# Two pairs of score banks and an earlier spread in one attention layer, sums one unit later in both

**Profile.** How to read it: one execution, slowest core, us unless ns; L and a number is a source line. 1 busy time by engine, 2 the same in 40 slices (tenths; PEclk the granted TensorE clock), 3 DMA queues, 4 the chain that set the end, 5 groups by cost and what they waited for, 6 DMA issues and landing times. The chain is left out here.

```text
span 7766.1 us, 126354 instructions
## 1 busy us (share of the span) xinstructions
PE 4874.0 (63%) x25890; PEld 3139.6 (40%) x25891; DVE 4598.6 (59%) x11835; ACT 3400.3 (44%) x10561; POOL 4865.1 (63%) x5473
## 2 busy tenths in 40 slices
PE   2000025555578888878888855556555688888887
PEld 1000015444456666656666633333333233333334
DVE  7333324343365555555555567777777788888885
ACT  1000014444422222222222237776776588778884
POOL 5777777777747777547777636555552655555550
PEclk9555556666689999989999969898898799999999
DMA  6111124444446666446666423333231322222220
GB/s 227 51 32 32 32 80 144 146 146 146 137 138 180 178 178 180 135 125 179 179 178 180 139 61 95 85 85 85 82 87 47 81 75 76 75 75 75 76 75 16
DMA packets 439741, 853.45 MB, mean 110 GB/s; under 512 B 114818, under 2 KB 174758, under 8 KB 438342
## 3 DMA queue, kind: packets, MB, share of 16 engines
q0 software_dynamic: 184768, 416.45, 20.0%
q1 hardware_dynamic: 250566, 418.57, 17.2%
q10 hardware_dynamic: 4032, 15.08, 0.5%
HBM read 704.40 MB, written 145.25 MB: 109 GB/s over the span
## 5 line engine op out<-in xcount | busy, mean ns | idle before, releaser
L1751 POOL DMA_INDIRECT rows<-t_both,src x1664 | 1614.8, 970 | 1015.5 <-ACT wr L1841 591.6
L625 POOL DMA_INDIRECT rows<-t_mlp,src x1664 | 1577.7, 948 | 721.7 <-issue 390.3
L2044 DVE TENSOR_REDUCE tmax<-vb 128x4 f32<-128x1024 f32 x832 | 1016.1, 1221 | 419.9 <-PE vb L1922 286.8
L926 ACT ACTIVATE h<-hs 128x512 f32<-128x512 f32 x832 | 524.9, 631 | 1571.8 <-DVE hs L993 1391.3
L993 DVE TENSOR_TENSOR hs<-pp,rows 128x512 f32<-128x512 f32 x832 | 574.7, 691 | 976.7 <-DMA rows<-t_mlp,src 926.4
L1841 ACT ACTIVATE wr<-rows,w 128x128 f32<-128x128 f32 x3328 | 994.9, 400 | 0.4 <-ACT w L1826 0.4
L1921 PE MATMUL vb<-masked,away 128*128 128x512 bf16 x1664 | 689.3, 414 | 465.6 <-DVE tmax L2044 307.1
L1899 PE MATMUL pa<-wr,oh 128*128 128x512 f32 x1664 | 890.1, 652 | 104.1 <-ACT wr L1841 103.1
L517 POOL DMA_INDIRECT sorted_records<-rec,idx x782 | 762.7, 975 | 305.8 <-issue 237.9
L625 POOL DMA_INDIRECT rows<-t_rel,hw x832 | 786.9, 946 | 260.3 <-issue 229.0
L937 PE MATMUL pa<-h,oh 128*128 128x257 f32 x3328 | 883.8, 389 | 5.2 <-ACT h L926 5.2
(11 more groups left out here) (307 smaller groups left out, 7241.8 us busy)
## 6 DMA issues: line engine op xcount, KB each, us to landing
oht<-turned_onehots SPq DMA_DIRECT2D x416, 256.0 KB, 2.9
at<-attr_t SPq DMA_DIRECT2D x416, 156.0 KB
oh<-onehots SPq DMA_DIRECT2D x208, 256.0 KB, 2.8
at<-attr_t SPq DMA_DIRECT2D x416, 78.0 KB
onehots<-oh SPq DMA_DIRECT2D x104, 256.0 KB, 2.1
turned_onehots<-oht SPq DMA_DIRECT2D x104, 256.0 KB, 2.1
rows<-t_mlp,src POOLq DMA_INDIRECT x1664
rows<-t_both,src POOLq DMA_INDIRECT x1664, 2.6
```

Of the source, the lines that this page charges most:

```text
L625: pool.indirect_dma_start(out=self.rows[:, slot // GU, 2 * (slot % GU) + t, :], out_offset=None, in_=self.table, in_offset=bass.IndirectOf ...
L1751: pool.indirect_dma_start(out=rows[:, g % RING, 2 * v + t, :], out_offset=None, in_=table, in_offset=bass.IndirectOffsetOnAxis(ap=k["src"] ...
L2044: dve.tensor_reduce(tmax[:, v, :], vb[:].rearrange("p t (h e) -> p h t e", h=HEADS), AX.XY, ALU.max).then_inc(s_red.sem, 1)
```

**Timings so far.**

| | before |
|---|---|
| median of 3 runs | 7773.45 us (7771.67 to 7775.44) |
| profiled execution | 7767.85 us, span 7766.1 us, mean granted TensorE clock 0.838 |
| busy, whole span | PE 4874.0 us (63%), DVE 4598.6 (59%), ACT 3400.3 (44%), POOL 4865.1 (63%) |
| narrow layer, 4800 to 5800 us | 300 reduces (units) in 1000 us: 13.3 us a group of four |
| wide layer, 6400 to 7400 us | 268 reduces in 1000 us: 14.9 us a group |

**Reference program.**

```
# layer 2 (narrow: each head weighs its own 32 of 128 features), layer 3 (wide: each head weighs all 128)
e   = leaky_relu(a_s[src] + a_d[dst], 0.2)            # a score per edge and head
m   = segment_max(e, dst);  ex = exp(e - m[dst])
den = segment_sum(ex, dst)
agg = segment_sum(row[src] * ex[:, :, None], dst)     # divided by den at the end
```

**Modification.** In the narrow layer `vb` has two pairs of banks instead of one (`NVB`), so the score matmuls of unit u wait for the reduce of unit u - 2. There, too, `copy_scores`, `turn` and `spreads` of the next group come earlier in the step (`soon`), and `spreads` stands ahead of `weights`. In both layers the sums of a unit on TensorE and their addition on VectorE come one unit later: unit v of group g - 2 at place v + 1 of step g, the last one at place 0 of step g + 1. VectorE then reads 13 block numbers at each step in place of 12. The ring of the wide layer stays as it was.

```diff
@@ -1682,6 +1682,8 @@
     s_l16, s_lt = ([p.sig(f"{name}{r}") for r in range(DEEP)] for name in ("onehot_load", "turned_load"))
     s_row = [[p.sig(f"ring{r}_{v}") for v in range(GU)] for r in range(RING)]
     SNAPS, LINKS = 7, 4
+    soon = not wide
+    NVB = 1 if wide else 2
     with ExitStack() as ctx:
         rows = f32(ctx, nc, "rows", [P, RING, GT, SC + D])
         parts16 = f32(ctx, nc, "score_parts", [P, 2, GT, SC])
@@ -1708,7 +1710,7 @@
         else:
             wr = f32(ctx, nc, "wr", [P, 2, GT, W + HEADS])
             w = wr[:, :, :, W:W + HEADS]
-        vb = ctx.enter_context(nc.psum_tensor(unique("vb"), [P, 2, 512], F32))
+        vb = ctx.enter_context(nc.psum_tensor(unique("vb"), [P, 2 * NVB, 512], F32))
         tb, em = bank(ctx, nc, "tb"), bank(ctx, nc, "em")
         pa = [bank(ctx, nc, f"pa{q}") for q in range(2)]
         pd = [bank(ctx, nc, f"pd{q}") for q in range(2)] if wide else None
@@ -1849,12 +1851,14 @@
                             products(g - 2, r - 2, v + 1, before == 2)
                         if v == 1 and before >= 1 and after >= -1:
                             onehots(g - 1, r - 1, i, before <= 2)
-                        if v == 2 and after >= 1:
+                        if v == (0 if soon else 2) and after >= 1:
                             copy_scores(g + 1, r + 1, i, before < 1)
+                        if v == 2 and soon and after >= 1:
+                            spreads(g + 1, r + 1, before < 1)
                         if v == 3:
                             if before >= 1 and after >= -1:
                                 weights(g - 1, r - 1, before <= 2)
-                            if after >= 1:
+                            if not soon and after >= 1:
                                 spreads(g + 1, r + 1, before < 1)
                             if before >= 1 and after >= -1:
                                 products(g - 1, r - 1, 0, before == 1)
@@ -1914,22 +1918,25 @@
                             if v == 0:
                                 pe.wait_ge(s_away.sem, s_away.at(g + 1))
                                 pe.wait_ge(s_spread.sem, s_spread.at(g + 1))
-                            if not (before == 0 and v == 0):
-                                pe.wait_ge(s_red.sem, s_red.at(u))
+                            if not (before == 0 and v < NVB):
+                                pe.wait_ge(s_red.sem, s_red.at(u - NVB + 1))
                             for t in range(2):
-                                o, j = vb[:, t, :], 2 * v + t
+                                o, j = vb[:, 2 * (v % NVB) + t, :], 2 * v + t
                                 pe.matmul(o, away[:, q, j, :], a["masked"][:].rearrange("p h e -> p (h e)"), start=True, stop=False)
                                 mm = pe.matmul(o, a["tile"][:, j, :], spread[:, q].rearrange("p h e -> p (h e)"), start=False, stop=True)
                             mm.then_inc(s_bank.sem, 1)
                         if v == 1 and before >= 1 and after >= -1:
                             values(g - 1, r - 1, i, before == 1)
-                        if v == 3 and after >= 1:
+                        if v == (1 if soon else 3) and after >= 1:
                             turn(g + 1, r + 1, False)
-                        if before >= 2:
-                            agg(g - 2, r - 2, i, v, before == 2)
+                        if v >= 1 and before >= 2:
+                            agg(g - 2, r - 2, i, v - 1, before == 2)
+                        if v == 0 and before >= 3:
+                            agg(g - 3, r - 3, i, GU - 1, before == 3)
                 over_steps(pe, step)
                 for x in range(2):
                     step(GROUPS + x, LOOP + x, GROUPS // LOOP - 1, GROUPS, -1 - x)
+                agg(GROUPS - 1, LOOP - 1, GROUPS // LOOP - 1, GU - 1, False)
 
             @block.vector
             def _(dve):
@@ -2034,30 +2041,33 @@
 
                 def step(g, r, i, before, after):
 
-                    back, own = min(before, 2), after >= 0
-                    count = GU * (back + own) if after >= -1 else GU
-                    blocks = blocks_at(4 * (g - back), count)
+                    own = after >= 0
+                    back = min(4 * before, 9)
+                    count = back + (GU if own else 0) if after >= -1 else back - GU
+                    blocks = blocks_at(4 * g - back, count)
                     for v in range(GU):
                         u = 4 * g + v
                         if own:
                             dve.wait_ge(s_bank.sem, s_bank.at(u + 1))
-                            dve.tensor_reduce(tmax[:, v, :], vb[:].rearrange("p t (h e) -> p h t e", h=HEADS), AX.XY, ALU.max).then_inc(s_red.sem, 1)
+                            dve.tensor_reduce(tmax[:, v, :], vb[:, 2 * (v % NVB):2 * (v % NVB) + 2, :].rearrange("p t (h e) -> p h t e", h=HEADS), AX.XY, ALU.max).then_inc(s_red.sem, 1)
                         if v == 0 and before >= 1 and after >= -1:
-                            merge(u - 1, GU - 1, blocks[GU * back - 1], False)
-                            snapshot(g - 1, r - 1, blocks[GU * (back - 1):GU * back])
+                            merge(u - 1, GU - 1, blocks[back - 1], False)
+                            snapshot(g - 1, r - 1, blocks[back - 4:back])
                         if v >= 1 and own:
-                            merge(u - 1, v - 1, blocks[GU * back + v - 1], before == 0 and v == 1)
-                        if v == 0 and before > 2:
-                            rescale(g - 2, r - 2, blocks[0])
+                            merge(u - 1, v - 1, blocks[back + v - 1], before == 0 and v == 1)
+                        if v == 0 and before >= 3:
+                            add(g - 3, GU - 1, blocks[back - 9], before == 3)
+                            rescale(g - 2, r - 2, blocks[back - 8])
                         if v == 1 and after >= 1:
                             no_own(g + 1, r + 1, i, before < 1)
                         if v == 2 and before >= 1 and after >= -1:
                             exponents(g - 1, r - 1, i, before == 1)
-                        if before >= 2:
-                            add(g - 2, v, blocks[v], before == 2)
+                        if v >= 1 and before >= 2:
+                            add(g - 2, v - 1, blocks[back - 8 + v - 1], before == 2)
                 over_steps(dve, step)
                 for x in range(2):
                     step(GROUPS + x, LOOP + x, GROUPS // LOOP - 1, GROUPS, -1 - x)
+                add(GROUPS - 1, GU - 1, blocks_at(UNITS - 1, 1)[0], False)
         if skip is not None:
             skip.close()
         s_z0.close(3), s_sn.close(SNAPS * GROUPS), s_c.close(LINKS * GROUPS), s_rs.close(GROUPS - 1)
```

**After the run.** Slower: a run takes 5.0% more time than it did.

The changed kernel takes 8163.32 us (median of 4 runs, 8162.56 to 8166.73) against 7774.44 us for the kernel before on the same chip: 1.0501 times as long, 95% interval 1.0483 to 1.0519. It is 389 us slower, where 185 us less was forecast. The profiled execution has a span of 8160.8 us at a mean granted TensorE clock of 0.796.

The account below looks back on a forecast made before the run. The prediction took VectorE, alternating with TensorE over one pair of banks, to set the narrow layer's pace. From 7773 us it took 180 us for the narrow layer and 5 us for the wide: 7588 us, range 7545 to 7660 us.

Parts of the forecast that it names:

- Two pairs of banks and an early spread free VectorE from its waits for the matmuls: Narrow layer: VectorE's idle before reduces, 152.3 us per 300 units or 211 us, goes; 85%, or 180 us, taken.
- Some of that gain turns into issue time: Narrow layer, step's start: reading 13 block numbers no longer hidden behind matmul wait; covered by taking 85% of 211 us.
- In the wide layer VectorE's order against TensorE stays: Wide layer: only the sums move, VectorE's reduces wait just 39 us for the matmuls; 5 us taken.
- TensorE's waits for ScalarE's products go with the later sums: Wide layer: TensorE's waits for ScalarE, 65.5 us in 268 units, should go.
- The strongest way to end slower: Wide layer: one-hot reload waits for later sums, holding VectorE 2 us in each of 104 steps; near 7800 us; slower 0.03.

**Why the prediction was wrong.**

**What made the kernel slower is the read of block numbers at each step's start.** Since the sums come one unit later, VectorE needs 13 numbers from entry 4g - 9 in step g, where it read 12 from 4g - 8. The read of 12 took 0.85 us, that of 13 takes 2.95 us, in each of some 200 steps of the two layers, and the step's first reduce, which stands behind it in the program, begins only when it is done (0.14 us after its end in one narrow step). In most steps the read begins 0.5 to 1 us before VectorE's work of the step before ends, so the short one was nearly hidden, and the long one leaves VectorE idle, for 2.15 us in one narrow step and 2.50 us in one wide step. Put alone into the kernel before, this read made it 392 us slower (8157.8 us); the whole change made it 389 us slower. Given a read of 16 numbers from 4g - 12 (1.10 us) and nothing else, the changed kernel takes 7684.7 us, 81 us less than the one before on the same chip. The start is what matters, not whether the count is a multiple of four: 16 numbers from 4g - 9 took 3.61 us, 17 from 4g - 12 took 1.34 us.

The 389 us in three steps, each kernel taken against the kernel before on its own chip (7765.8 to 7774.4 us):

| step | us | so far, against the kernel before |
|---|---|---|
| two pairs of banks and early spread, alone | -222 | -222 (7552.1 us) |
| sums one unit later, read of 16 from 4g - 12 | +140 | -81 (7684.7 us) |
| read of 13 from 4g - 9 in place of that one | +470 | +389 (8163.3 us) |

The second step holds a longer read as well, 1.10 us for 0.85 us. One more number in the read of 16, 0.24 us, cost 50 us (7734.7 us, one run), so some 50 of the 140 us are the read's by that estimate, and the rest the later sums'. Of the third step, 1.85 us in some 202 steps make 374 us; what the other 100 us or so come from was not taken apart. TensorE's granted clock is lower there (0.86 against 0.95 in 1000 us of the wide layer).

Point by point:

- *Two pairs of banks and an early spread free VectorE from its waits for the matmuls, 211 us in the narrow layer, of which 85% would be kept.* Right in direction and place: with these alone the narrow layer went from 1369.2 to 1157.0 us, 212 us. That this is so near 211 is in part luck. The waits for the matmuls did not all go: 46.0 us in 341 units remain, 56 us over the layer, so 155 of the 211 us were won. Most of the rest is idle time with no releaser before the reduces, 33.4 us in 300 units before and 3.3 us in 341 here, which the forecast had not counted on.
- *Some of that gain turns into issue time, since 13 numbers at a step's start are no longer hidden; 15% covers it.* This is the step that failed. The place was right and the size was not: 15% of 211 us is 32 us over 104 steps, 0.3 us a step, where the read grew by 2.1 us. No price was worked out for the read, and the wide layer, which has it too, was given none. The trace of the kernel before had no read from such a start to price it by, but it did have the read itself, by its line, at 0.85 us.
- *In the wide layer VectorE's order against TensorE stays, so about 5 us less.* Failed for the same reason: the read is in this layer too. It went from 1539.2 to 1838.9 us. With the read of 16 from 4g - 12 it still takes 1578.6 us, 39 us more than before.
- *TensorE's waits for ScalarE's products go with the later sums.* They did (in the wide layer 65.5 us in 1000 us to none listed), but they were worth nothing to VectorE. With the read of 16 and the later sums, the narrow layer takes 97 us more than without the later sums. There, idle time before the reduces is 121.8 us in 325 units against 52.3 in 341; for 416 units, 156 and 64 us. The difference of 92 us is about the loss, and 65 us of it is idle time with no releaser, where the read lies. The read's own 0.25 us more is some 20 us of it, estimated from the 21 us that a seventeenth number (0.24 us) cost this layer; how the rest divides between what stands ahead of the read and TensorE's lower granted clock in that stretch (0.78 against 0.88) was not tested. In the wide layer, by the same estimate (30 us), the read's length is most of the 38 us that the later sums came with (1540.9 to 1578.6 us).
- *The strongest way to end slower: the reload of the one-hots, a unit later, holds VectorE up in the wide layer, near 7800 us.* It did not act: the operation that needs the one-hots had no idle time before it in 1000 us of that layer. The read of block numbers, which did act, was counted only as a small loss of the narrow layer.

**What to carry to other kernels.**

A shift of one unit in a software pipeline also shifts every read that is indexed by step: keep the start of a register read at a multiple of four entries and read a few numbers too many, rather than just those needed from a start one short of it. Price such a read from the trace by its own line, since it is not counted as busy and appears elsewhere only as idle time with "issue" as its releaser. And time the parts of a change one at a time: the banks and the spread alone gave 222 us, and the later sums with their read, which came with them, lost all of it and more.

**What the runs showed of the hardware.**

A read of 4-byte numbers from SBUF into VectorE's registers had two prices by its start in the array. From starts that are a multiple of four entries, 4, 8, 12 and 16 numbers took 0.35, 0.60, 0.85 and 1.10 us: 0.063 us for each further number. From 4g - 9 and other starts one short of a multiple of four, 1, 5, 9, 13 and 16 took 0.31, 1.18, 2.06, 2.95 and 3.61 us: 0.22 us for each further number. A seventeenth number from a multiple of four cost 0.24 us. So four numbers more from the one start cost about what one number more costs from the other (0.25 and 0.22 us). Why was not tested, and starts one or two past a multiple of four were not tried. The read can begin while earlier work of VectorE still runs: in one narrow step it began at 5200.5 us, the last add ended at 5201.43, and of its 2.95 us some 2.02 lay behind that add, where VectorE idled for 2.15 us.

The Trainium skill, in "Runtime: NRT & Kernel Launch" (section "Instruction fetch mechanics"), gives a load into registers about 200 ns a register, even in bulk. It speaks of loads from HBM, and the reads here are from SBUF: those from starts one short of a multiple of four come near that figure (0.22 us each), and those from a multiple of four are more than three times cheaper (0.063 us), so it does not hold for them.
